# A test-time-training scan rewritten from two products a step to key moments with one product a step

**Trace summary.** The page is one execution under the profiler, slowest core; times in us unless marked ns, Lnnn a source line. Parts: engine busy times, 40 slices in busy tenths (PEclk is TensorE's granted clock), DMA queues, the critical chain, the costliest instruction groups (busy, mean ns, idle before and its releaser), DMA issues. The chain is left out here.

```text
span 2770.4 us, 53284 instructions
## 1 busy us (share of the span) xinstructions
PE 2369.5 (86%) x17192; PEld 2054.9 (74%) x17192; DVE 1892.6 (68%) x3680; ACT 1619.4 (58%) x3145; POOL 1307.5 (47%) x1189
## 2 busy tenths in 40 slices
PE   6977679775899995489999999999999773999994
PEld 5865458543899995478888888888788542999994
DVE  5555546463788886568876886888688452888885
ACT  4334433252688884167766775777577341788884
POOL 0000000076587886155553553555354076688785
PEclk9985589787899998689999999999999786999997
DMA  8523100322788886091000000000000022787786
GB/s 317 185 42 58 38 1 1 64 93 93 197 208 201 205 208 155 31 392 42 0 1 0 0 1 1 0 0 1 0 0 0 19 102 97 205 208 200 201 208 168
DMA packets 195801, 273.24 MB, mean 99 GB/s; under 512 B 52288, under 2 KB 138112, under 8 KB 195584
## 3 DMA queue, kind: packets, MB, share of 16 engines
q1 hardware_dynamic: 131200, 221.18, 25.7%
q0 software_dynamic: 64512, 50.96, 9.6%
HBM read 153.22 MB, written 139.59 MB: 106 GB/s over the span
## 5 line engine op out<-in xcount | busy, mean ns | idle before, releaser
L2131 DVE TENSOR_REDUCE att_bias<-low 128x1 f32<-128x1024 f32 x256 | 312.0, 1219 | 181.0 <-PE low L1917 181.0
L2058 ACT CAST att_turned_hi<-high 128x512 fp32r<-128x512 f32 x512 | 275.3, 589 | 254.2 <-PE high L1927 246.5
L1403 POOL DMA_INDIRECT moe_a_sum<-moe_a_e_y,moe_a_e_row x192 | 305.8, 1593 | 89.8 <-issue 66.6
L1403 POOL DMA_INDIRECT moe_b_sum<-moe_b_e_y,moe_b_e_row x192 | 304.3, 1585 | 92.1 <-issue 67.9
L2172 DVE TENSOR_TENSOR att_turned_lo<-high,att_turned_hi 128x512 fp32r<-128x512 f32 x512 | 326.7, 679 | 1.7 <-ACT att_turned_hi L2058 1.7
L2101 POOL TENSOR_TENSOR att_raw<-att_raw,att_cos 128x512 f32<-128x512 f32 x64 | 82.0, 1281 | 482.4 <-ACT att_raw L2033 482.4
L2037 ACT ACTIVATE att_probs<-low,att_bias 128x1024 f32<-128x1024 f32 x256 | 288.6, 1128 | 17.2 <-DVE att_bias L2131 17.2
L1927 PE MATMUL high<-ident,att_probs 128*128 128x128 f32 x2048 | 267.0, 273 | 0.1
L1927 PEld LDWEIGHTS high<-ident,att_probs 128*128 128x128 f32 x2048 | 237.4, 141 | 38.1 <-issue 1.9
L1938 PE MATMUL high<-att_turned_hi,mla_latent 128*128 128x512 f32 x512 | 217.6, 425 | 1.1 <-DVE att_turned_lo L2172 1.1
L1917 PE MATMUL low<-mla_keys_hi,att_query_hi 128*128 128x512 f32 x512 | 207.5, 405 | 8.8 <-POOL att_query_lo L2105 5.3
(11 more groups left out here) (445 smaller groups left out, 6895.3 us busy)
## 6 DMA issues: line engine op xcount, KB each, us to landing
slots_x<-zero SPq DMA_DIRECT2D x128, 390.0 KB, 5.2
moe_a_e_x<-slots_x SPq DMA_DIRECT2D x64, 390.0 KB, 4.6
moe_b_e_x<-slots_x SPq DMA_DIRECT2D x64, 390.0 KB, 4.7
moe_a_e_w<-in_l_gate_up SPq DMA_DIRECT2D x64, 368.0 KB
moe_b_e_w<-in_l_gate_up SPq DMA_DIRECT2D x64, 368.0 KB
moe_a_e_rows<-in_l_down SPq DMA_DIRECT2D x64, 128.0 KB
moe_b_e_rows<-in_l_down SPq DMA_DIRECT2D x64, 128.0 KB
moe_a_e_rows<-in_l_down SPq DMA_DIRECT2D x128, 48.0 KB
```

Source lines behind the costliest of these rows:

```text
L1403: pool.indirect_dma_start(out=core.sums[name][par], out_offset=bass.IndirectOffsetOnAxis(ap=row[par][:, j:j + 1], axis=0), in_=y[par][:, j ...
L2058: act.copy(turned_hi[par][:, 4 * q:4 * q + 4, j * P:(j + 1) * P], B[4 + q][:, :].rearrange("p (c k) -> p c k", k=P)).then_inc(hi_done[q], 1)
L2131: dve.tensor_reduce(bias[:, j % 2:j % 2 + 1], core.scores[j % 2][:, :], AX, ALU.max, negate=True).then_inc(bias_done, 1)
```

**Timings so far.**

| what | before |
|---|---|
| time, median of 3 runs | 2769.54 us (2768.72 to 2771.19) |
| the profiled execution's own time | 2772.18 us |
| its span | 2770.4 us |
| granted TensorE clock, mean of the span | 0.906 |
| TensorE busy over the span | 2369.5 us (86%) |
| VectorE busy over the span | 1892.6 us (68%) |
| ScalarE busy over the span | 1619.4 us (58%) |
| GpSimd busy over the span | 1307.5 us (47%) |

**Reference program.**

```python
k = k * cos + _rotate_half(k) * sin
k_c = k.reshape(B, H, nmb, MB, Dh).transpose(2, 0, 1, 3, 4)
v_c = v.reshape(B, H, nmb, MB, Dh).transpose(2, 0, 1, 3, 4)
W0 = jnp.broadcast_to(jnp.eye(Dh, dtype=x.dtype), (B, H, Dh, Dh))
inv_n = 2.0 / (MB * Dh)

def step(W, kv):
    kc, vc = kv
    z = jnp.einsum('bhsd,bhde->bhse', kc, W)
    grad = jnp.einsum('bhsd,bhse->bhde', kc, (z - vc) * inv_n)
    return (W - LR * grad, z)
_, zs = lax.scan(step, W0, (k_c, v_c))
```

**Change tried.** Per step and head the kernel now forms the moments K'K and K'V, in float32, in the projection: they are products of 32 token rows with 32 channel rows, and two masked copies of the keys (`masked`) leave only the rows of one step of a pair. VectorE and ScalarE turn them into `carry` = unit - STEP_SCALE K'K and `gain` = STEP_SCALE K'V. A step of the scan is then one product `carry` W and one addition of `gain`, and only 63 steps are run. The states are kept in a ring of 16; GpSimd spreads eight at a time (`wide_state`), TensorE forms z of a 128-token block for them between the steps, and ScalarE and VectorE take the halves that belong to a head. z is written straight to its place in SBUF. The DMA copies of rows, the clearing of the wide row buffer and the way of z through DRAM are gone. In PE's program the scan is written out step by step where it was a loop. The norm's banks move to 2 and 3 so that banks 4 to 7 are free for moments and z.

```diff
+        QUADS, PAIR = 4, 2 * DH0
+        PER_TILE = P // MB
         PARTS = SEQ // P
-        PER_PART = STEPS0 // PARTS
-        HALF = STEPS0 // 2
-        QUADS, PAIR = 4, 2 * DH0
+        RING = 2 * PER_TILE
...
-        norm = Norm(core, ctx, "ttt", sem, X, keep_xt=False, order=ORDER)
+        norm = Norm(core, ctx, "ttt", sem, X, keep_xt=False, order=ORDER, banks=(2, 3))
...
         crossed = sb("crossed", [P, GT * DK, P])
-        rows_out = [sb(f"rows_out{i}", [P, GT * DK, 2, P]) for i in range(2)]
-        step_keys = [sb(f"step_keys{i}", [P, BATCH, DK, MB]) for i in range(2)]
-        step_rows = [sb(f"step_rows{i}", [P, P]) for i in range(2)]
+        rows = [sb(f"rows{i}", [P, GT * DK, 2, P]) for i in range(2)]
+        masked = [sb(f"masked{i}", [P, 2, GT * DK, P]) for i in range(2)]
...
+        carry = sb("carry", [P, BATCH, STEPS0 * DK, PAIR])
+        gain = sb("gain", [P, BATCH, STEPS0 * DK, DH0])
+        state = sb("state", [P, RING, NBG, DH0])
+        wide_state = sb("wide_state", [P, NBG, RING, PAIR])
         z = sb("z", [P, TILES, D])
         w_o = sb("w_o", [P, DK, D])
...
-        upper = lambda b: slice(64 * b, 64 * b + 64)
-        of_step = lambda b, h: slice(32 * (DK * b + h), 32 * (DK * b + h) + MB)
         quad = lambda q: slice(32 * q, 32 * q + 32)
-        z_banks = core.high[:, :].rearrange("p (q n) -> p q n", q=QUADS)[:, :, 0:PAIR]
-        sums = core.low[:, :].rearrange("p (q n) -> p q n", q=NBG)[:, :, 0:PAIR]
-        by_quad = lambda ap: ap.rearrange("s a (q n) -> s (a q) n", n=PAIR)
+        of_head = lambda i: slice(DH0 * i, DH0 * i + DH0)
+        of_round = lambda v: slice(16 * (v % 2), 16 * (v % 2) + 16)
+        of_batch = lambda b: slice(DK * b, DK * b + DK)
+        ring = lambda i: slice(PER_TILE * (i % 2), PER_TILE * (i % 2) + PER_TILE)
         by_head = lambda ap: ap.rearrange("p g (h d) -> p g h d", d=DH0)
+        of_moments = core.high[:, :].rearrange("p (s c n) -> p s c n", c=2, n=PAIR)
+        of_z = core.high[:, :].rearrange("p (q g i n) -> p i g q n", q=QUADS, i=2, n=PAIR)[:, :, 0:NBG, :, :]
+        def of_step(t):
+            i, r, parity = t // PER_TILE, t % PER_TILE // 2, t % 2
+            return ((i // 2 * QUADS + r) * 2 + i % 2) * 2 * DK + parity * DK
+        def steps_of(v):
+            n, at = v // 4, v % 4
+            first = of_step(PER_TILE * (GT * (n // 2) + 2 * (at // 2)) + 4 * (at % 2))
+            return n % 2, slice(first, first + 16)
...
                 sp.dma_start(dst[:], io[src]).then_inc(out_weights_in, 16)
...
             def project(n):
                 pe.wait_ge(norm.xg_done, n + 1)
                 if n:
-                    pe.wait_ge(keys_rotated, n)
-                    pe.wait_ge(values_out, n)
-                for w, b0, done in ((w_k, 0, keys_mm), (w_v, 4, values_mm)):
+                    pe.wait_ge(keys_done, n)
+                for w, b0, done in ((w_k, 0, keys_mm), (w_v, 2, values_mm)):
                     for j in range(GT):
                         for k in range(DK):
                             last = pe.matmul(B[b0 + j // 2][:, (j % 2) * D:(j % 2 + 1) * D],
                                              norm.xg[:, k, j * P:(j + 1) * P], w[:, k, :],
                                              start=(k == 0), stop=(k == DK - 1))
                     last.then_inc(done, 1)
+            def turn(n):
                 if n + 1 < GROUPS:
-                    norm.tensor(pe, n + 1, norm.banks_read(n))
+                    norm.tensor(pe, n + 1, [(values_out, n + 1)])
                 pe.wait_ge(keys_rotated, n + 1)
-                if n:
-                    pe.wait_ge(keys_done, n)
                 for h in range(DK):
                     for j in range(GT):
-                        last = pe.transpose(B[2 + h][:, j * P:(j + 1) * P], rows_out[n % 2][:, DK * j + h, 0, :],
+                        last = pe.transpose(B[h][:, j * P:(j + 1) * P], rows[n % 2][:, DK * j + h, 0, :],
                                             core.ident[:, :])
                 last.then_inc(keys_turned, 1)
-            def step(t, par):
-                pe.wait_ge(step_in, t + 1)
+            def moments(n):
+                pe.wait_ge(values_out, n + 1)
+                for i in range(2):
+                    pe.wait_ge(masked_done[i], n + 1)
+                for v in range(4 * n, 4 * n + 4):
+                    if v >= 2:
+                        pe.wait_ge(carried, v - 1)
+                    for tile in range(2):
+                        for i in range(2):
+                            for h in range(DK):
+                                j, at = v % 4 // 2 * 2 + tile, 2 * P * tile + P * i + 2 * PAIR * h
+                                for r in (v % 2 * 2, v % 2 * 2 + 1):
+                                    for q in range(QUADS):
+                                        last = pe.matmul(B[4 + r][quad(q), at:at + 2 * PAIR],
+                                                         masked[n % 2][quad(r), i, DK * j + h, quad(q)],
+                                                         rows[n % 2][quad(r), DK * j + h, :, quad(q)], start=True, stop=True)
+                    last.then_inc(moments_mm, 1)
+            def step(t):
                 for b in range(BATCH):
                     pe.wait_ge(state_done[b], t + 1)
-                    pe.wait_ge(z_kept[b], t + 1)
-                    pe.sem_inc(begun, 1)
                     for h in range(DK):
                         for q in range(QUADS):
...
+                            last = pe.matmul(B[b][quad(q), DH0 * h:DH0 * h + DH0], carry[quad(q), b, of_step(t) + h, :],
+                                             state[quad(q), t % RING, DK * b + h, :], start=True, stop=True)
+                    last.then_inc(step_mm[b], 1)
+            def outputs(i, b, h):
+                if h == 0:
+                    pe.wait_ge(widened, BATCH * i + b + 1)
+                    if i:
+                        pe.wait_ge(z_done, i)
+                at = 2 * PAIR * (DK * b + h)
+                for r in range(QUADS):
+                    for q in range(QUADS):
+                        token = SEQ * b + P * i + 32 * r
+                        first = PER_TILE * (i % 2) + 2 * r
+                        last = pe.matmul(B[4 + q][quad(r), at:at + 2 * PAIR], keys[quad(q), h, token:token + 32],
+                                         wide_state[quad(q), DK * b + h, first:first + 2, :], start=True, stop=True)
+                if b == BATCH - 1 and h == DK - 1:
+                    last.then_inc(z_mm, 1)
...
                 project(n)
-            pe.wait_ge(out_weights_in, 80)
+                if n:
+                    moments(n - 1)
+                turn(n)
+            moments(GROUPS - 1)
             pe.wait_ge(keys_done, GROUPS)
...
+            pe.wait_ge(carried, 4 * GROUPS)
+            for t in range(STEPS0 - 1):
+                step(t)
+                i, at = t // PER_TILE - 1, t % PER_TILE
+                if i >= 0 and 1 <= at <= 4:
+                    outputs(i, (at - 1) // DK, (at - 1) % DK)
             for b in range(BATCH):
-                pe.wait_ge(z_kept[b], STEPS0 + 1)
-                pe.wait_ge(state_done[b], STEPS0 + 1)
+                for h in range(DK):
...
                     norm.scalar_std(act, n + 1)
                 act.wait_ge(values_mm, n + 1)
                 if n >= 2:
-                    act.wait_ge(rows_in[n - 2], 16 * DK * PER_PART)
+                    act.wait_ge(moments_mm, GT * (n - 1))
                 for q in range(2):
-                    last = act.activation(rows_out[n % 2][:, 4 * q:4 * q + 4, 1, :],
-                                          B[4 + q][:, :].rearrange("p (g m) -> p g m", m=P), ACT.Copy, scale=STEP_SCALE)
+                    last = act.copy(rows[n % 2][:, 4 * q:4 * q + 4, 1, :],
+                                    B[2 + q][:, :].rearrange("p (g m) -> p g m", m=P))
                 last.then_inc(values_out, 1)
+                act.wait_ge(keys_rotated, n + 1)
+                if n == 0:
+                    act.wait_ge(out_weights_in, 80)
+                act.mul(masked[n % 2][:, 0, :, :], rows[n % 2][:, :, 0, :], mask[:, 0:1]).then_inc(masked_done[0], 1)
+            def gains(n):
+                if n == 0:
+                    act.wait_ge(factors, 3)
+                for v in range(4 * n, 4 * n + 4):
+                    b, at = steps_of(v)
+                    act.wait_ge(moments_mm, v + 1)
+                    act.mul(gain[:, b, at, :], of_moments[:, of_round(v), 1, of_head(0)], plus[:, 0:1]).then_inc(gain_half, 1)
+            def turned(n):
                 if n + 1 < GROUPS:
                     norm.scalar_copies(act, n + 1, [(values_mm, n + 1)])
                 act.wait_ge(keys_turned, n + 1)
                 for h in range(DK):
-                    last = act.copy(keys[:, h, GW * ORDER[n]:GW * ORDER[n] + GW], B[2 + h][:, :])
+                    last = act.copy(keys[:, h, GW * ORDER[n]:GW * ORDER[n] + GW], B[h][:, :])
...
```

(196 more changed lines are left out.)

**Forecast.** The prediction took the scan's chain of 64 steps, 118.2 us with nothing hidden behind it, as the bound. Scan 53 less, projection 28 more and z's return 1 less took 2769.5 to about 2743 us, range 2718 to 2775.

**Effect.** The edit cost 0.61% of the run time.

| | before | after |
|---|---|---|
| time, median of 3 runs | 2769.54 us | 2784.97 us (2784.87 to 2789.33) |
| ratio to before, 95% interval | | 1.0061 (1.0043 to 1.0079) |
| span of the profiled execution | 2770.4 us | 2783.1 us |
| granted TensorE clock, mean | 0.906 | 0.906 |

What follows compares the result with a forecast made beforehand.

Steps and rivals of the forecast that it cites:

- the moments as 27 us: In the projection: 1,024 small matmuls added to a TensorE already full, 18 to 37 us, taken as 27 us.
- the scan as 65 us: In the scan: 47 us for 63 steps, 12 us and 6 us for z; 65 us in all, 53 less.
- One crossing of engines a step falls away: In the scan: one of two TensorE-VectorE crossings removed, a step about 0.75 us, 63 steps 47 us.
- The 18 us put in for z: In the scan: 12 us of delay from 28 z calls at 0.45 us, 6 us for VectorE's z additions.
- Projection 28 us longer: In the projection: moments 27 us, waiting for turned keys' copies some 6, removed work 5 less; plus 28 us.
- 6 for waits on turned keys: In the projection: waiting for the turned keys' copies before the next group adds some 6 us.
- 5 back: In the projection: the start product and the clearing of the wide rows are gone, 5 us less.
- The price of the 27 us: In the projection's moments: 64 matmuls take 2.3 us at clock 0.50 and half at 1.00, over 16 rounds.
- The way of z through DRAM against a last z block: After the scan: z's return through DRAM becomes a last z block of nearly the same length, 1 us less.
- The strongest way to slower: In the projection: moments' products don't run four side by side, 81 us more, about 2824 us; slower given 0.11.

**Why the prediction was wrong.**

**The main cause.** The change writes out some 10,000 small TensorE instructions where the kernel before ran a loop of a few hundred for its scan, and TensorE stops for 1.25 to 2.2 us at 26 of the some 40 portions of 256. With four short ones, this idle time is 44.7 us in the kernel after, 19.5 us in the moments and 25.2 us in the scan. It is shown from both sides. With half of the moments and most of the scan in loops, the same number and order of products at fixed addresses, the kernel took 2761.5 us, 23.5 us less than after and less than before; the idle time fell by 24.6 us and the fetched instruction packets from 84 to 64. And the kernel before, with nothing changed but its scan loop written out, took 2846.8 us, 76.7 us more, with 32 packets more and 33 stops of 81.4 us.

**The step that failed.** The forecast of 2743 us added up the moments as 27 us and the scan as 65 us from the pace of small products in a loop, and had no term for the supply of written-out instructions. That term measured 44.7 us. Taken off by subtraction, 2785 us would be 2740; this is an estimate, as no kernel here is free of the stops. That it comes so near to 2743 is in part luck: without its stops the scan would be 58 us and not 65, while the projection would have grown by 32 us and not 28.

The Trainium skill, "Runtime: NRT & Kernel Launch", section "Instruction fetch mechanics", says that instructions are refilled in blocks of 16 KiB, 256 of them. The trace agrees: 128 matmul records with their weight loads between stops. The same section calls the cost of crossing a block mostly hidden and has kernels prefer full unrolling where possible. Here the measurement decides otherwise: 1.25 to 3.3 us at most blocks, where a product costs about 30 ns at a clock of 0.50 (3.86 us for 256 records, two a product).

**Step by step.**

- *One crossing of engines a step falls away, and a step takes 0.75 us.* Right: 0.73 us between the additions of two steps.
- *Scan 65 us with z between the steps.* Measured 83.3 us. The 18 us put in for z were ample, as 58 us are left when the stops are taken off. The missing term is the 25.2 us of stops. The pace of small records was taken from a loop, 32 records in 0.51 us, and used for written-out code; that pace holds only while the instructions are there.
- *Projection 28 us longer: 27 for the moments, 6 for waits on turned keys, 5 back.* Measured 51.6 us longer. TensorE was busy for 29.9 us with the moments, close to the 27; the waits on the keys' copies were 3.9 us in three times, and the first norm's write, 5.59 us beside GpSimd's clearing, fell to 1.38 us. Again the missing term is the stops, 19.5 us, and with them some 3 us of a slower clock in the neighbouring products (below).
- *The price of the 27 us: 2.3 us for 64 products, 128 records, at a clock of 0.50, and half at 1.00.* The size was near, the working was not: 32 records in 0.51 us make 2.0 us for 128, and doubled for the double width 4.1. In the kernel after, 128 records took 1.9 to 2.0 us at 0.50, and at 1.00 1.3 us by the pace of a stretch of 254 in 2.63 us.
- *The way of z through DRAM against a last z block, 1 less.* Measured 0.8 us more; it is small either way.
- *The strongest way to slower: the products of the moments don't overlap on the array, 2824 us.* It wasn't that. 256 of their records took 3.86 us in the loop, 15 ns each, though one lasts about 0.3 us; one after the other they would have taken some 77 us. The kernel became slower by a way that the prediction didn't name, though the diff shows it in one line: a `Fori` over steps became a Python `for`. The products of the moments are written out too.

**What else it might have been.** In the scan the clock is no part of it: 0.50 in the scan before and after, and also in the loop that ran 27.1 us without a stop. In the projection it is a small part. Before, the granted clock was 1.00 from 192.0 to 219.2 us; after, it was 0.69 over 190.0 to 271.3 us, and the products behind the moments ran slower for it, as the keys' products of the second group, before and after:

```profile
189.25 3.62 PE L713 MATMUL low<-ttt_w_k,ttt_xg 128*128 128x256 f32 x16
```

```profile
210.41 5.18 PE L703 MATMUL low<-ttt_w_k,ttt_xg 128*128 128x256 f32 x16 [1.26 <-ACT ttt_keys L829]
```

Over the projection TensorE's busy time outside the moments grew from 41.0 to 44.4 us. In the moments themselves 128 records took 1.3 us at 1.00 and 1.9 to 2.0 us at 0.50. In the first three groups of the kernel after, the clock fell from 1.00 to 0.50 at or soon after the first stop of the moments, and the fourth group's began at 0.50; but a loop pass of 256 records without a stop also ran at 0.50, so the rows don't tell whether the stops or the small products brought it down. Nor was TensorE short of its partners' results: with the scan in a loop, its waits for VectorE were 6.7 us in all. What isn't settled is why the next portion isn't there in time, and what makes one stop longer than another.

**What to carry to other kernels.**

Count the instructions that a change writes out on TensorE, not only its busy time: many small float32 products (four instructions each) turn a dense stretch into one that is fed by instruction fetch, and here most portions of 256 instructions cost 1.25 to 3.3 us. Where a stage is a chain of tiny products, a loop is worth trying, or fewer and wider products (that second way was not tried here). The loops that were put into the new kernel repeat fixed addresses; what a loop costs whose addresses move from pass to pass isn't shown. In a profile the sign is idle time by "issue" at equal distances in records, together with more packets on an instruction queue.

**What the runs showed of the hardware.**

- In written-out stretches of small products TensorE stops for 1.25 to 2.2 us (after) and 2.0 to 3.3 us (scan of before, written out) at most portions of 256 instructions, even with some 3.5 us of work ahead of the stop, so that the next portion was not simply fetched behind that work.
- A loop of 768 instructions of products, three portions, ran its later passes without being fed again: the looped scan's last full stop before the loop's end falls into its first pass, and ten portions' worth of instructions then ran without one, with 12 packets fewer on the instruction queue.
- Small float32 products on tiles of 32 rows and 32 columns, 64 columns wide, follow each other at 15 ns a record at a granted clock of 0.50 (3.86 us for 256), and at 10 ns at 1.00 (2.63 us for 254), though a single record lasts 0.21 to 0.31 us.
